# Rotary exchange of K and Q: accumulating transfers against TensorE matmuls

### What does this kernel compute?

```python
def _rope(x, pos, theta):
    ...
    x1, x2 = (x[..., ::2], x[..., 1::2])
    r1 = x1 * cos - x2 * sin
    r2 = x1 * sin + x2 * cos
    return jnp.stack([r1, r2], axis=-1).reshape(x.shape)

def _L0_attn_ref(x, W_kqv, W_o):
    kqv = x @ W_kqv.T
    K, Q, V = jnp.split(kqv, 3, axis=-1)          # then to 16 heads of 64
    Q = _rope(Q, pos, THETA)
    K = _rope(K, pos, THETA)
    scores = jnp.einsum('bhqd,bhkd->bhqk', Q, K) / jnp.sqrt(d)
    scores = jnp.where(causal, scores, finfo.min)
    probs = jax.nn.softmax(scores, axis=-1)
    out = jnp.einsum('bhqk,bhkd->bhqd', probs, V)
    return out.transpose(0, 2, 1, 3).reshape(b, L, h * d) @ W_o.T

def _L0_ffn_ref(x, W_r, W_k, W_v, mu_r, mu_k):
    x_prev = ...                                   # x one token earlier
    xr = mu_r * x + (1.0 - mu_r) * x_prev
    xk = mu_k * x + (1.0 - mu_k) * x_prev
    return sigmoid(xr @ W_r.T) * (square(relu(xk @ W_k.T)) @ W_v.T)

xn = _layernorm(x)
x = x + _L0_attn_ref(xn, ...) + _L0_ffn_ref(xn, ...)
```

### What does the change do?

`kt` and `q` now hold what one filler leaves: 128 rows by 512 tokens, two heads above each other. The exchange is made in PSUM: `ident` times the cosine product plus `swap` times the sine product, in the bank that the filler itself had used, in the step after the filler. ScalarE copies the bank to `kt` or `q`. The products go to two buffers in turn. The score matmul takes its 64 rows by the head's parity, no longer by the chunk's. The accumulating transfers and the moves are gone, the weight ring has five slots (`NSLOT`), and `tmp` has two buffers. The diff, cut to its core:

```diff
-NSLOT = 4
+NSLOT = 5
...
-        def swap_add(b, kind, half):
-            e.wait_ge(v_fl, evac(kind, b, 4 * half + 3))
-            for blk in range(4):
-                o, i = 32 * blk, 32 * (blk ^ 1)
-                e.dma_start(out=rot[o:o + 32], in_=call[i:i + 32], accum_op=OP.add).then_inc(d_rope, 16)
-        def k_moves(b, half): ...
-        def q_moves(b, half): ...
...
         def wait_bank(i):
             k = last_on_bank(BANK[i], i)
-            if k >= 0:
+            if k >= 0 and FILL[k][1] in "KQ":
+                e.wait_ge(a_rope, rope_count(k))
+            elif k >= 0:
                 e.wait_ge(a_fl if by_act(FILL[k][1]) else v_fl, evac_count(k))
...
+        def rope(i):
+            R = rope_count(i)
+            e.wait_ge(v_fl, evac_count(i))
+            if R == 1:
+                e.wait_ge(g_init, 9)
+            e.matmul(bank(BANK[i]), ident[:], by_cos[R % 2], start=True, stop=False)
+            e.matmul(bank(BANK[i]), swap[:], by_sin[R % 2], start=False, stop=True).then_inc(p_rope, 1)
+
         def scores(b, u, chunks, base):
             h, t, tl, j = unit(b, u)
+            r = 64 * (h % 2)
...
-                qs = qd3[r:r + 64, h, 128 * t:128 * t + 128]
-                mm = e.matmul(ps[:, co:co + N], qs, kt4[r:r + 64, h, chn // 2, 0:N], start=True, stop=not D)
+                qs = q3[r:r + 64, h // 2, 128 * t:128 * t + 128]
+                mm = e.matmul(ps[:, co:co + N], qs, kt3[r:r + 64, h // 2, 512 * chn:512 * chn + N], start=True, stop=not D)
...
-                if u % 32 == 0:
-                    e.wait_ge(d_km[u // 32], 32 * (b + 1))
-                    e.wait_ge(d_qm[u // 32], 64 * (b + 1))
+                if u % 8 == 0:
+                    e.wait_ge(a_rope, rope_count(INDEX["K", b, u // 8]))
+                    e.wait_ge(a_rope, rope_count(INDEX["Q", b, u // 8]))
...
+            if g - 1 in AT and FILL[AT[g - 1]][1] in "KQ":
+                rope(AT[g - 1])
             if g in AT:
                 filler(AT[g], 0)
...
             if kind == "s" and b > 0:
-                e.wait_ge(d_qm[1], 64 * b)
+                e.wait_ge(p_rope, rope_count(INDEX["Q", b - 1, 7]))
...
+                if rope_count(i) > 2:
+                    e.wait_ge(p_rope, rope_count(i) - 2)
...
+        def rope_out(i):
+            st, kind, b, n = FILL[i]
+            if kind == "Q" and b:
+                e.wait_ge(p_qk, chunks_before(b - 1) + ((b - 1) % NJ + 1) * 8 * (n + 1))
+            if kind == "K" and b and b % NJ == 0:
+                e.wait_ge(p_qk, chunks_before(b - 1) + NJ * 8 * (n + 1))
+            e.wait_ge(p_rope, rope_count(i))
+            out = q3[:, n, :] if kind == "Q" else kt3[:, n, 512 * (b % NJ):512 * (b % NJ) + 512]
+            e.activation(out, bank(BANK[i]), AF.Copy).then_inc(a_rope, 1)
...
             if 0 <= g < 64 * NBLK:
                 soft(g // 64, g % 64)
...
+            if g in AT and FILL[AT[g]][1] in "KQ":
+                rope_out(AT[g])
             if g + 1 in AT and by_act(FILL[AT[g + 1]][1]):
                 take(AT[g + 1])
```

More of the change, by code:

```diff
@@ L217, in load_step, with rope_count @@
     return FIRST if w < NSLOT else FILL[stream_end(w - NSLOT)][0] + 1
+ROPES = [i for i, f in enumerate(FILL) if f[1] in "KQ"]
+def rope_count(i):
+    return ROPES.index(i) + 1
 def last_on_bank(bank, i):
@@ L263, in build_program @@
     vtok = sbuf("vtok", [128, KTT * C], BF16)
-    qd = sbuf("qdup", [128, H * 512], BF16)
+    q = sbuf("q", [128, CH * 512], BF16)
     xn = sbuf("xn", [128, CH * 513], BF16)
@@ L273, in build_program @@
     mapblk = sbuf("mapblk", [128, 1024], F32)
-    tmp = sbuf("tmp", [128, 512], F32)
+    tmp = [sbuf(f"tmp{i}", [128, 512], F32) for i in range(2)]
     rb = [sbuf(f"rb{i}", [128, 512], BF16) for i in range(2)]
@@ L279, in build_program @@
     ones = sbuf("ones", [128, 128], BF16)
+    ident = sbuf("ident", [128, 128], BF16)
+    swap = sbuf("swap", [128, 128], BF16)
     mu2 = sbuf("mu2s", [128, 2 * CH], F32)
@@ L298, in build_program @@
     wb3 = [wbuf[i][:].rearrange("p (c f) -> p c f", c=CH) for i in range(NSLOT)]
-    kt4 = kt[:].rearrange("p (h c t) -> p h c t", h=H, c=2)
+    kt3 = kt[:].rearrange("p (c t) -> p c t", c=CH)
     vt3 = vtok[:].rearrange("p (k d) -> p k d", k=KTT)
-    qd3 = qd[:].rearrange("p (h t) -> p h t", h=H)
+    q3 = q[:].rearrange("p (c t) -> p c t", c=CH)
     xn_ap = xn[:]
@@ L306, in build_program @@
     f33 = f3[:].rearrange("p (c t) -> p c t", c=CH)
-    call = rt[:][:, 0:2048].rearrange("p (c t) -> p c t", c=4)
-    rot = rt[:][:, 2048:4096].rearrange("p (c t) -> p c t", c=4)
+    by_sin = [rt[:][:, 1024 * i:1024 * i + 512] for i in range(2)]
+    by_cos = [rt[:][:, 1024 * i + 512:1024 * i + 1024] for i in range(2)]
     rtw = rt[:].bitcast(F32)
@@ L328, in build_program @@
     d_r = [sem(f"d_r{i}") for i in range(2)]
[L329 to L333, removed]
+    d_mu, d_x, d_map, d_y, d_res = (sem("d_" + n) for n in ("mu", "x", "map", "y", "res"))
+    p_fl, p_qk, p_pv, p_rope = sem("p_fl"), sem("p_qk"), sem("p_pv"), sem("p_rope")
     v_init, v_fl, v_msq, v_cent, v_ln, v_dif, v_mixr, v_mixk, v_xt, v_max, v_rec, v_lsum, v_ev = (
@@ L337, in build_program @@
                                 "lsum", "ev"))
-    a_fl, a_exp, a_rstd = sem("a_fl"), sem("a_exp"), sem("a_rstd")
+    a_fl, a_exp, a_rstd, a_rope = sem("a_fl"), sem("a_exp"), sem("a_rstd"), sem("a_rope")
     g_init, g_f, g_sq, g_rb = sem("g_init"), sem("g_f"), sem("g_sq"), sem("g_rb")
@@ L493, in gate @@
                 e.wait_ge(v_mixk, 8 * b + n + 1)
-                e.tensor_scalar(out=f33[:, n, :], in0=tmp[:], scalar1=0.5, scalar2=0.5,
+                e.tensor_scalar(out=f33[:, n, :], in0=tmp[n % 2][:], scalar1=0.5, scalar2=0.5,
                                 op0=OP.mult, op1=OP.add).then_inc(g_f, 1)
@@ L525, in gpsimd @@
                 e.wait_ge(g_init, 4)
+                e.affine_select(out=ident[:], in_=ident[:], pattern=[[-1, 128]],
+                                compare_op=OP.is_equal, fill=0.0, base=0, channel_multiplier=1).then_inc(g_init, 1)
+                e.wait_ge(g_init, 5)
+                for blk in range(4):
+                    e.affine_select(out=swap[32 * blk:32 * blk + 32, :], in_=swap[32 * blk:32 * blk + 32, :],
+                                    pattern=[[-1, 128]], compare_op=OP.is_equal, fill=0.0, base=32 * (blk ^ 1),
+                                    channel_multiplier=1).then_inc(g_init, 1)
+                e.wait_ge(g_init, 9)
             for w in range(NSLOT, len(STREAM)):
@@ L537, in gpsimd @@
                         x_sq(b, c)
[L538 to L548, removed]
+                if b < LASTB and step_of("Q", b, 7) + 1 == g:
+                    x_load(b + 1)
                 if step_of("v", b, 7) + 1 == g:
@@ L616, in filler @@
                 mm.then_inc(p_fl, 1)
+        def rope(i):
+            R = rope_count(i)
+            e.wait_ge(v_fl, evac_count(i))
+            if R == 1:
+                e.wait_ge(g_init, 9)
+            e.matmul(bank(BANK[i]), ident[:], by_cos[R % 2], start=True, stop=False)
+            e.matmul(bank(BANK[i]), swap[:], by_sin[R % 2], start=False, stop=True).then_inc(p_rope, 1)
         def scores(b, u, chunks, base):
             h, t, tl, j = unit(b, u)
+            r = 64 * (h % 2)
             kext = 512 * (b % NJ) + 128 * (t + 1)
             for k, chn in enumerate(chunks):
-                N, r = min(512, kext - 512 * chn), 64 * (chn % 2)
+                N = min(512, kext - 512 * chn)
                 co, D = 512 * (base + k), (128 if chn == b % NJ else 0)
-                qs = qd3[r:r + 64, h, 128 * t:128 * t + 128]
-                mm = e.matmul(ps[:, co:co + N], qs, kt4[r:r + 64, h, chn // 2, 0:N], start=True, stop=not D)
+                qs = q3[r:r + 64, h // 2, 128 * t:128 * t + 128]
+                mm = e.matmul(ps[:, co:co + N], qs, kt3[r:r + 64, h // 2, 512 * chn:512 * chn + N], start=True, stop=not D)
                 if D:
@@ L647, in score_wait @@
                         i = last_on_bank(bk, end + 1)
+                        if FILL[i][1] in "KQ":
+                            e.wait_ge(a_rope, rope_count(i))
                         e.wait_ge(a_fl if by_act(FILL[i][1]) else v_fl, evac_count(i))
@@ L708, in vector @@
         e.memset(sel[:], 1.0)
+        e.memset(ident[:], 1.0)
+        e.memset(swap[:], 1.0)
         e.memset(mtile[:], 0.0).then_inc(v_init, 1)
@@ L731, in take @@
             if kind == "s" and b > 0:
-                e.wait_ge(d_qm[1], 64 * b)
[L733 to L738, removed]
+                e.wait_ge(p_rope, rope_count(INDEX["Q", b - 1, 7]))
+            if kind in "KQ":
+                if n % 4 == 0:
+                    e.wait_ge(d_map, 16 * (b + 1))
+                if rope_count(i) > 2:
+                    e.wait_ge(p_rope, rope_count(i) - 2)
             if kind == "O" and n == 0:
@@ L750, in take @@
             elif kind == "K":
-                c = n % 4
```

(19 more changed lines are left out.)

### What does the profiler show before the change?

How to read it: one execution, slowest core, us unless ns; L and a number is a source line. 1 busy time by engine, 2 the same in 40 slices (tenths; PEclk the granted TensorE clock), 3 DMA queues, 4 the chain that set the end, 5 groups by cost and what they waited for, 6 DMA issues and landing times.

```text
span 2120.2 us, 31107 instructions; the slowest of 8 cores (2067.1 to 2120.2 us)
## 1 busy us (share of the span) xinstructions
PE 1411.6 (67%) x8576; PEld 633.3 (30%) x8576; DVE 1201.1 (57%) x1744; ACT 798.6 (38%) x1504; POOL 449.7 (21%) x581
## 2 busy tenths in 40 slices
PE   4466857674856767557755795868685776776764
PEld 2122323231323423222322342323242342322322
DVE  3434455464746766547664365646673667664662
ACT  0023223342434535336532241435252543444651
POOL 4234222321113111013111251132111311111100
PEclk8687979897989988878887998989797898887886
DMA  8799999999999999997999989999999899999874
GB/s 134 133 181 161 191 158 183 230 170 147 181 175 187 194 186 171 157 184 156 173 165 116 203 177 153 178 217 170 173 189 158 188 199 185 163 171 193 167 154 109
DMA packets 698629, 364.91 MB, mean 172 GB/s; under 512 B 617552, under 2 KB 654432, under 8 KB 697440
## 3 DMA queue, kind: packets, MB, share of 16 engines
q1 hardware_dynamic: 643712, 272.72, 69.3%
q0 software_dynamic: 54752, 90.20, 28.3%
HBM read 169.88 MB, written 31.46 MB: 95 GB/s over the span
## 4 chain that ended last, share of the span: by engine, by line
SPq 29%; PE 24%; DMA 20%; issue 10%; DVE 8%; ACT 5%; POOL 3%; DVEq 0%; ACTq 0%; POOLq 0%
SPq L400 23%; PE ps L613 14%; DMA pt<-pbuf 11%; PE ps L669 3%; SPq L409 3%; DMA rr<-rb 3%; PE ps L625 3%; DMA wtmp<-wbuf 3%; DMA rt<-rt 2%; PE ps L601 2%; DVE nm L802 2%; SPq L375 1%; POOL f L477 1%; ACT pbuf L888 1%; DMA qdup<-rt 1%
## 5 line engine op out<-in xcount | busy, mean ns | idle before, releaser
L882 ACT ACTIVATE pbuf<-ps,nm 128x128 bf16<-128x128 f32 (+11 forms) x384 | 365.5, 953 | 624.1 <-DVE nm L802 464.0
L802 DVE TENSOR_REDUCE nm<-ps 128x1 f32<-128x128 f32 (+11 forms) x384 | 387.2, 1013 | 305.4 <-PE ps L630 223.9
L613 PE MATMUL ps<-f,wbuf 128*128 128x512 bf16 x1536 | 413.8, 412 | 84.0 <-ACT tmp L905 36.1
L625 PE MATMUL ps<-ktil,qdup 64*128 64x512 bf16 (+3 forms) x1280 | 270.0, 374 | 299.7 <-DMA qdup<-rt 104.2
L613 PE MATMUL ps<-xn,wbuf 128*128 128x512 bf16 x1024 | 281.5, 419 | 76.8 <-DVE rt L758 33.1
L669 PE MATMUL ps<-pt,vtok 128*64 128x256 bf16 (+2 forms) x2048 | 186.0, 316 | 155.1 <-DMA pt<-pbuf 147.0
L486 POOL CAST rb<-rec 128x256 bf16<-128x256 f32 (+1 forms) x96 | 49.3, 514 | 982.4 <-DVE rec L828 982.4
L886 ACT ACTIVATE pbuf<-ps,nm 128x1024 bf16<-128x1024 f32 x128 | 142.5, 1113 | 248.8 <-DVE ps L812 197.3
L625 PEld LDWEIGHTS ps<-ktil,qdup 64*128 64x128 bf16 x1280 | 67.2, 94 | 560.9 <-issue 560.3
L812 DVE TENSOR_SCALAR_CACHE_REDUCE ps<-ps,nm 128x640 f32<-128x640 f32 (+3 forms) x128 | 139.8, 1092 | 151.6 <-PE ps L625 77.0
L613 PEld LDWEIGHTS ps<-f,wbuf 128*128 128x128 bf16 x1536 | 138.9, 103 | 276.0 <-issue 154.6
(11 more groups left out here) (62 smaller groups left out, 1401.9 us busy)
## 6 DMA issues: line engine op xcount, KB each, us to landing
wbuf<-wtmp SPq DMA_DIRECT2D x196, 512.0 KB, 4.6
rt<-rt POOLq DMA_DIRECT2D x128, 128.0 KB, 7.3
qdup<-rt POOLq DMA_DIRECT2D x64, 256.0 KB, 10.0
y<-f POOLq DMA_DIRECT2D x8, 2048.0 KB, 19.6
wtmp<-wbuf SPq DMA_DIRECT2D x28, 512.0 KB, 6.6
xn<-x POOLq DMA_DIRECT2D x8, 1024.0 KB, 16.5
ktil<-rt POOLq DMA_DIRECT2D x32, 256.0 KB, 7.0
pt<-pbuf SPq DMA_TRANSPOSE x512, 4.8
```

The costliest lines, as they stand in the source:

```text
L613: mm = e.matmul(out, wb[:, ci, 128 * fc2:128 * fc2 + 128], rhs, start=(ci == 0), stop=(ci == CH - 1))
L625: mm = e.matmul(ps[:, co:co + N], qs, kt4[r:r + 64, h, chn // 2, 0:N], start=True, stop=not D)
L802: e.tensor_reduce(out=nm[:, u:u + 1], in_=ps[:, co:co + kext], axis=AX.X, op=OP.max, negate=True).then_inc(v_max, 1)
L882: e.activation(P[:, 0:kext], ps[:, co:co + kext], AF.Exp, bias=nm[:, u:u + 1], scale=1.0, accum_out=l0[:, u:u + 1]).then_inc(a_exp, 1)
```

### How fast was the old version?

| | before |
|---|---|
| time, median of 3 | 2096.73 us (2096.51 to 2117.95) |
| profiled execution, its own time | 2121.75 us |
| its span on the slowest core | 2120.2 us (the 8 cores: 2067.1 to 2120.2) |
| mean granted TensorE clock of that core | 0.846 |
| TensorE matmul busy (PE) | 1411.6 us, 67% |
| TensorE weight loads (PEld) | 633.3 us, 30% |
| VectorE (DVE) | 1201.1 us, 57% |
| ScalarE (ACT) | 798.6 us, 38% |
| GpSimd (POOL) | 449.7 us, 21% |
| data moved | 364.91 MB, mean 172 GB/s |

### Faster or slower?

Faster: a run takes 2.8% less time than it did.

The time after is 2051.02 us (median of 4 runs, 2046.41 to 2083.18), against 2105.0 us for the kernel before in its 4 runs. The ratio is 0.9715, 95% interval 0.9659 to 0.977: 2.85% faster, about 60 us of the 2096.73 us before. That is above the predicted range. Some executions fall into a slower state, with a lower granted clock on one die (here the one of 2083.18 us): every ratio, and every difference given as one "by the medians", is of the other executions alone. On TensorE the mean granted clock rose from 0.846 to 0.892 and matmul busy time from 1411.6 to 1581.3 us (67% to 77% of the span).

A forecast was written before the change was run, and what follows sets the result against it. The prediction took the DMA engines to bound the kernel where the change acts. Savings of 237 us from the removed transfers, less 65 us for the exchange, net 172 us, gave 1925 us, range 1845 to 2015.

The forecast's parts named there:

- The DMA engines bound the kernel: Where the change acts: two queues fill 69.3% and 28.3% of the engines' span; removing 224 transfers saves 237 us.
- TensorE's 104 us of waiting for the Q moves: TensorE no longer waits for `qdup<-rt`: 104 us in 5 waits come off.
- its 147.0 us for the transposes: TensorE's waits on `pt<-pbuf`: half, 73 us, comes back as the transposes meet less traffic.
- SyncE's issuing of the transposes: 23% of the chain, 488 us; at 13% less load 60 us come off.
- The prediction's upper bound: Removed transfers split by bytes: 13% of the span, at most some 275 us if transfers alone set the pace.
- The early blocks turn three banks and hide most: In the early blocks, three banks in turn hide most of the added exchange; no separate size given.
- 1.14 us more each: 64 K and Q steps with all fillers in bank 7: 0.54 + 0.60 us each, 73 us, counted as 65.
- 256 matmuls are 69 us of TensorE: The exchange's added matmuls on TensorE, at 0.27 us each, 69 us.
- Score matmuls share a row half, which I count as nothing: Score matmuls of one unit on one row half: no cost, as they take about their columns' time already.
- The strongest way to slower: All 128 exchanges hold TensorE 1.14 us, 146 us; freed DMA removes only 104: 2139 us; slower by over 1%: chance 0.05.

### Why was the prediction wrong: 60 us gained, not 172?

The prediction was a saving of 237 us from the removed transfers, less 65 us for the exchange on TensorE and ScalarE, 1925 us. Measured were 2051.02 us, ratio 0.9715 to before (0.9659 to 0.977), 2.85% or 60 us. The main cause: **the rotary exchange on TensorE and ScalarE gives back 183 us of the 271 us that the removed transfers bring**, where 65 us were predicted. Its matmuls by themselves cost 32 us; the other 151 us are the order in which TensorE, VectorE and ScalarE take turns around them, with the copies. The ledger has the difference of two measured ratios to the kernel before, times 2096.73 us, in each line. The ratio is 0.8706 for the kernel after with the exchange left out and the score rows chosen as before, 0.8842 with the exchange alone left out, 0.8993 with the exchange's matmuls put back into that kernel where nothing waits for them, and 0.9715 for the kernel after:

| part | ratios | us | predicted |
|---|---|---|---|
| transfers removed (with the fifth weight slot and the second `tmp`) | 1 to 0.8706 | -271 | -237 |
| score matmuls of a unit on one row half | 0.8706 to 0.8842 | +29 | 0 |
| exchange: its 256 matmuls alone | 0.8842 to 0.8993 | +32 | |
| exchange: order and copies around them | 0.8993 to 0.9715 | +151 | +65 with the line above |
| sum | 1 to 0.9715 | -60 | -172 |

Point by point:

- **"The DMA engines bound the kernel", and taking 42 MB off them brings 237 us: right in the main.** With the exchange left out and the score rows as before, so that only the removed transfers, the fifth slot and the second `tmp` remained, the kernel took 1827.62 us, 12.9% or 271 us less. Four weight slots in place of five cost 9 to 19 us, so the fifth slot is little of that; the second `tmp` was not tried alone. 42 MB of transfers put back on a scratch tile that no compute engine reads cost 172 us (8%) over the same kernel without them; of that, by a 3% share of the chain, some 67 us may be GpSimd's own waiting for them. TensorE's 104 us of waiting for the Q moves are gone, and of its 147.0 us for the transposes 60.8 are left (half was predicted). SyncE's issuing of the transposes, from which 60 us were to come off, fell from 23% of the chain to 6%; a share of the chain is no price, so that term stays unpriced. The prediction's upper bound, the 13% of engine time that the traffic held, lies next to the 12.9%, but the 12.9% holds waits and buffers as well and the transfers put back gave 8%, so that nearness is partly luck.
- **"The early blocks turn three banks and hide most": the step that failed.** It looked at who holds a bank, not at the order in which TensorE's program has its work. The exchange of one filler stands ahead of the next filler, and it waits for VectorE's two products (0.69 + 0.68 us). So the next filler waits as well, though it needs no bank of that exchange, and VectorE then waits for that filler. The round from one Q filler to the next takes 3.88 us, 0.42 to 0.64 us of it TensorE's wait for VectorE. With the exchange moved behind the next filler in 66 of the 128 cases, and nothing else changed, the round took 2.97 us and the kernel 2003.33 us, ratio 0.947: 51 us back. The three-bank stretches then took 745 us where they had taken 821, and 741 us without any chain or copy (means of the 8 cores). So the early blocks hid next to nothing, and TensorE's order was the reason. The Trainium skill, "TensorE: Matmul & The Clock Gate", Part 3, "Packing small matmuls", says that matmuls keep strict order and are not reordered; the trace agrees, as in the round above the exchange started at 441.95 us and the filler behind it at 442.38 us.
- **"1.14 us more each" in the 64 steps with one bank, 65 us in all: too small a price.** The kernel has 56 such steps, not 64. In them the loop filler, VectorE, exchange, copy, filler has no overlap: TensorE waits for VectorE ahead of the exchange (0.82 us in a round of two K fillers), which the sum left out, and again for the copy (1.13 us, of which 0.60 is the copy). The one-bank stretches took 940 us, 945 with the exchange moved elsewhere, and 844 without chain and copies (means of the 8 cores): 96 us are the chain's, 1.7 us a step, matmuls not counted. How they divide between the copy, the held bank, the wait for VectorE and the clock (granted 0.88 and 0.90 there, against 0.93 and 0.96 without the chain) was not tried.
- **256 matmuls are 69 us of TensorE.** They covered 81.8 us, and with nothing waiting for them they cost 32 us. Only the pairs of the 64 steps, 0.54 us each or 35 us, went into the predicted sum.
- **"Score matmuls share a row half, which I count as nothing": wrong by 14 to 29 us.** The reason given was that they take about their columns' time already. One lasts 374 ns on average in both kernels, but two on different halves overlap, and it is the covered time that tells: 270.0 us before, 367.5 after. Taking the rows by the key chunk again brought the covered time back to 268.7 us and the kernel to 2020.39 us, ratio 0.9646. So two thirds or more of the 99 us did not show in the time, as TensorE was busy only 77% of the span.
- **The strongest way to slower** was that all 128 exchanges hold TensorE up, 146 us, while the transfers give back only 104. The exchanges cost even more, 183 us, but the removed transfers brought 271, and so the kernel is faster and not slower.

Each cost in the ledger is isolated by a run; the gain in its first line is a sum of three things, of which the load of the transfers and the fifth slot were tried by themselves. The intervals of the ratios are 0.5 to 1.2 points wide to either side, so the 29 us of the score rows and the 32 us of the matmuls are known only roughly. For the score rows two pairs of kernels, with and without the exchange, gave 28 and 29 us by their medians.

### What carries over to other kernels?

When work moves from transfers to compute engines, write the new loop down in each engine's own program order. A free buffer hides nothing if the instruction that waits stands ahead of the work that could run; place the dependent part one piece of work later. The time that the added instructions cover was a poor estimate of their cost: 82 us covered, 32 us when nothing waited for them, 183 us in their chain with the copies. Where transfers fill the span, take the waits for a removed group and its load apart: here the transfers put back, with nothing but GpSimd waiting for them, were worth 172 us, and everything together 271 us. And where instructions of one engine overlap, compare the time that they cover, not the mean of one.

### What did the runs show of the hardware?

- Two score matmuls of 64 rows and 512 columns take 0.39 us in all on different halves of TensorE's rows, and 0.55 to 0.60 us on the same half, in the same place of the program and at a granted clock of 1.00. The mean duration of one hardly moves (373 and 374 ns); only the covered time tells the two apart, 268.7 against 367.5 us over 1280. The Trainium skill, "TensorEngine Tiling (Array Packing)", section "Key Properties", says that different tiles can run LdWeights and Matmul in parallel; the trace agrees with these numbers.
- Transfers whose data no compute engine reads lengthened the kernel by 172 us: the software queue's share rose from 14.7% to 27.2%, and the chain's share of issuing and landing transfers from 19% to 35%, 12 of these 16 points at the transposes beside them and 3 at GpSimd's waits for the added transfers themselves.
- TensorE's mean granted clock was 0.846 before and 0.892 after, with the engine busy 67% and 77% of the span, and its unchanged work got cheaper: the 1536 `f` matmuls covered 413.8 us before and 396.1 after. The busy share alone does not order the clocks: with the score rows taken by the key chunk it was 73%, lower than after, and the clock (median of a die) 0.900 and 0.904, higher than the 0.891 and 0.890 after.
